# Order of VectorE's two jobs in each phase of a graph layer: dense comparisons ahead of the tables of gathered tiles

### Which function is being tuned?

```python
e = relu(bn(edge_attr @ ee_w1 + ee_b1, ee_g1, ee_bb1)) @ ee_w2 + ee_b2
h = h + segment_sum(e, dst, N)
neigh = segment_sum(h[src], dst, N)
z = h + neigh
z = relu(bn(z @ mlp_w1 + mlp_b1, mlp_g1, mlp_bb1))
z = relu(bn(z @ mlp_w2 + mlp_b2, mlp_g2, mlp_bb2))
out = layernorm(x + z)
```

### What was edited?

In each phase `match_set` for the next unit is issued before the two calls of `make_onehot` and not after them. Apart from that, GpSimd resets the DMA state of the stage's semaphores at the beginning of every round, the first included, and SyncE waits at the end of the stage for the three weight loads that it has issued.

```diff
                 def _(pool):
+                    pool.dma_reset(range(min(s.num for s in unit_sems), max(s.num for s in unit_sems) + 1))
                     for s in unit_sems:
                         pool.sem_clear(s)
...
                         sp.dma_start(t, a[n]).then_inc(weights_back, 16)
+                    sp.wait_ge(weights_back, 16 * 3)
...
                             if c == 3 and not opening:
                                 add_dense(s - 1, 1 - v)
+                            if not last:
+                                match_set(*after, c)
                             if c < len(LISTS) - 1 and not opening:
                                 for q in range(PIECES_AT[c + 1], PIECES_AT[c + 2]):
                                     make_onehot(*before, q)
                             if c == len(LISTS) - 1:
                                 for q in range(PIECES_AT[1]):
                                     make_onehot(turn, v, q)
-                            if not last:
-                                match_set(*after, c)
-
```

### Where does the old version spend its time?

One profiled execution on the slowest core, in us unless ns is written; L12 is line 12 of the kernel. 1 busy time (PEld: TensorE's weight loads), 2 busy tenths in 40 slices (PEclk: granted clock), 3 DMA queues, 4 the chain that ended last, 5 costly groups with the idle time before them and its releaser, 6 DMA issues. The chain is left out here.

```text
span 2034.2 us, 57924 instructions
## 1 busy us (share of the span) xinstructions
PE 1777.3 (87%) x18791; PEld 1689.7 (83%) x18791; DVE 1481.9 (73%) x3178; ACT 1028.9 (51%) x3069; POOL 1342.9 (66%) x1326
## 2 busy tenths in 40 slices
PE   7699999999995319989989989989989989989876
PEld 7699999999992119989989989989989989989725
DVE  4499999999995466766766767767767767767476
ACT  0122222222222226666666666666666666666576
POOL 4388888888880045676766766767677767767405
PEclk9799999999997759999999999999999999999988
DMA  9433333333326742333333333333333333333206
GB/s 251 116 104 103 103 105 106 105 106 104 103 83 172 228 130 77 98 101 98 100 99 99 100 101 96 101 100 98 98 101 100 102 96 100 101 97 100 69 21 232
DMA packets 144068, 223.99 MB, mean 110 GB/s; under 512 B 50411, under 2 KB 92527, under 8 KB 143978
## 3 DMA queue, kind: packets, MB, share of 16 engines
q0 software_dynamic: 41904, 113.70, 19.1%
q1 hardware_dynamic: 99441, 109.17, 18.7%
q10 hardware_dynamic: 2689, 0.70, 0.2%
HBM read 201.31 MB, written 22.16 MB: 110 GB/s over the span
## 5 line engine op out<-in xcount | busy, mean ns | idle before, releaser
L1046 POOL DMA_INDIRECT near_rounded<-h_scratch,near x848 | 802.3, 946 | 375.5 <-issue 232.5
L1157 ACT CAST near_rounded<-ps 128x250 fp32r<-128x250 f32 (+1 forms) x2650 | 764.9, 388 | 397.9 <-PE ps L1066 244.1
L1087 PE MATMUL ps<-h_split,near_rounded 128*128 128x256 f32 x5194 | 725.9, 286 | 0.5 <-ACT near_rounded L1157 0.5
L1087 PEld LDWEIGHTS ps<-h_split,near_rounded 128*128 128x128 f32 x5194 | 652.7, 189 | 0.9 <-ACT near_rounded L1157 0.9
L1185 DVE TENSOR_SCALAR near<-ps,near 128x123 int32<-128x123 f32 x1325 | 437.6, 397 | 1.7 <-DMA near<-dense_scratch 1.5
L1066 PE MATMUL ps<-near 128*128 128x100 fp8e4 (+1 forms) x6625 | 333.4, 207 | 110.2 <-DVE near L1187 109.9
L1197 DVE TENSOR_TENSOR near_rounded<-ps,near 128x224 fp32r<-128x224 f32 x424 | 163.7, 387 | 349.7 <-PE ps L1099 349.7
L597 PE MATMUL ps<-edge 128*128 128x96 f32 x3328 | 414.6, 278 | 0.0
L1066 PEld LDWEIGHTS ps<-near 128*128 128x128 fp8e4 x6625 | 306.2, 98 | 126.1 <-issue 119.7
L597 PEld LDWEIGHTS ps<-edge 128*128 128x128 f32 x3328 | 389.2, 192 | 0.0
L539 ACT ACTIVATE early<-early 128x512 fp32r<-128x512 f32 x208 | 145.1, 720 | 385.2 <-DMA early<-in_edges_t 364.9
(11 more groups left out here) (168 smaller groups left out, 949.1 us busy)
## 6 DMA issues: line engine op xcount, KB each, us to landing
early<-in_edges_t SPq DMA_DIRECT2D x416, 128.0 KB, 2.6
near_rounded<-h_scratch,near POOLq DMA_INDIRECT x848
edge<-in_edges SPq DMA_DIRECT2D x26, 512.0 KB, 5.2
h_scratch<-h_split SPq DMA_DIRECT2D x24, 512.0 KB, 3.4
edge<-in_x_t SPq DMA_DIRECT2D x24, 256.0 KB, 3.5
late<-in_x_t SPq DMA_DIRECT2D x24, 256.0 KB, 3.7
out<-late SPq DMA_DIRECT2D x24, 256.0 KB, 2.8
near<-dense_scratch SPq DMA_DIRECT2D x53, 37.5 KB
```

Of the source, the lines that this page charges most:

```text
L1046: pool.indirect_dma_start(near_rows[:, t, :].bitcast(F32), None, h_dram, bass.IndirectOffsetOnAxis(ap=idx[:, v, t:t + 1], axis=0)).then_in ...
L1087: mm = pe.matmul(dense_sums[v], counts[half][:, j - first - half * HALF, :], h_split[:, j * ROW:(j + 1) * ROW], start=(opening and j == 0) ...
L1157: act.copy(counts[half][:, 0:blocks, k * SET * SLOTS:(k + 1) * SET * SLOTS].rearrange("p b (t w) -> p b t w", w=SLOTS), ps[:, LIST_BANKS[k ...
```

### How long did it take before?

| | before |
|---|---|
| time, median of 3 runs | 2036.4 us (2033.24 to 2041.13) |
| profiled execution, time / span | 2036.03 us / 2034.2 us |
| busy over the whole span | PE 1777.3, DVE 1481.9, POOL 1342.9, ACT 1028.9 us |
| busy from 1000 to 1850 us (in the loop over units) | PE 778.95, DVE 598.33, POOL 592.67, ACT 564.92 us of 850 |
| granted TensorE clock from 1000 to 1850 us | 1.00 |

### What did the forecast say?

TensorE was taken to pace the loop over units, with GpSimd's gathers (20.0 us a unit) the close next bound. 2036 - 91 (wait removed) + 5 (GpSimd falling behind and reset) = 1950 us, between 1940 and 1972.

### Faster or slower?

New time over old: 0.9589, so faster.

| | before | after |
|---|---|---|
| time, median of 4 runs | 2036.79 us (2033.24 to 2041.13) | 1953.21 us (1952.0 to 1955.04) |
| span of the profiled execution | 2034.2 us | 1951.9 us |

The ratio of the times is 0.9589, with a 95% interval from 0.9569 to 0.961. The kernel is 83.6 us faster; 1950 us was forecast.

A forecast was written before the change was run, and what follows sets the result against it.

The forecast's parts named there:

- The main cause: Unit boundary: VectorE's last comparisons stand behind a table awaiting a buffer; put first, they end about 2 us before TensorE's need.
- The tables: VectorE's tables move back at most 2.4 us, but each is needed about 4 us later; none should stop TensorE.
- The strongest way to slower: Tables, now last in each phase, come late for TensorE's sums, say 2.3 us a unit: 2062 us; chance of slower 0.03.
- The removed wait: TensorE's wait at a unit's first lists goes: 1.79 us each, 91 us over 51 unit boundaries.
- GpSimd's share: GpSimd's gathers fall behind by 0.1 to 0.5 us a unit, mostly absorbed by running ahead; 0 to 15 us allowed.
- the reset: Added reset of the stage's semaphores on GpSimd: a few us allowed, for which no row has a price.

The follow-up runs named there:

- the new order alone: Kernel before with match_set ahead of make_onehot in all five phases, without the reset and the wait for weight loads: 1951.3 us, ratio 0.9573.

### Why was the prediction right, and where its terms were off?

**The main cause, forecast and shown.** VectorE worked through its instructions in the order of the program. In the last phase of a unit a table of gathered tiles waited 1.83 to 1.87 us for TensorE to release a buffer, and the last set of comparisons, which TensorE needed for the next unit's first lists and which had all its inputs, stood behind that table. TensorE's records show a wait of 1.79 us for it at each of 51 unit boundaries. The forecast was that with the comparisons first the last set ends about 2 us before TensorE needs it, and that the wait goes. After the change the set ended at 1215.79 us and the lists started at 1217.78, 1.99 us later, with no wait. With only that one table moved behind the set, and everything else as before, the kernel took 1951.86 us, against 2036.89 before and 1953.21 with the full change. With everything changed except the last phase it took 2036.78 us. The Trainium skill ("Trainium Architecture — The Big Picture", section "Inside one NeuronCore") says that each engine has its own instruction stream and meets the others only through semaphores. The trace agrees: moving one 0.39 us instruction within VectorE's stream changed TensorE's wait from 1.79 us to none.

**The tables come late enough, and don't hurt.** The forecast held that a table made later in its phase still comes in time, since TensorE needs it a phase later. After the change no wait of TensorE for a table shows between 900 and 1770 us. The strongest way to slower, late tables at 2.3 us a unit, didn't occur.

**The removed wait was undersized.** The forecast took 1.79 us from the wait's records and 51 x 1.79 = 91 us. A unit in fact went from 21.68 to 19.74 us while TensorE was the bound, which is 1.94 us, or 99 us for 51. The records' idle time in front of the lists reads 0.15 us short because the recorded ends of matmuls are modelled: from the start of the last packing to the start of the lists it is 3.13 us before (1215.00 to 1218.13) and 1.19 us after (1216.59 to 1217.78), while that packing is recorded as 1.35 us long in both, 0.16 us into the lists that follow it after. The distance between equal instructions a unit apart doesn't have that fault.

**GpSimd's share was undersized, because its lead absorbed none of it.** The forecast was that GpSimd falls behind by 0.1 to 0.5 us a unit, that its lead absorbs most of that, and that 0 to 15 us are left, with 5 us for it and the reset together in the sum. The loss a unit was right: sixteen gathers take 20.05 us and TensorE's work 19.74, so GpSimd loses 0.31 us. The lead lasted until 1530 us. From there 14 units ran at GpSimd's pace, which cost 14 x 0.31 = 4.3 us, and in the whole stage TensorE waited 12.4 us for gathered rows, nearly all of it at the end and 11.5 more than before. Together that is 15.8 us, and 51 units at 0.31 us are 15.8 us too: the lead only put the price off. At the end TensorE needs the last unit's rows with no other work in between, and even in the kernel before it waited 0.90 us for the last of them, so there was no slack to use up.

The gathers ran without a stop from 787.18 to 1828.34 us: they set the length of the stage from its second unit on, though TensorE showed no wait for most of it. With two of a unit's sixteen gathers left out the kernel took 1937.21 us, 14 under the 1951.3 of the new order alone, timed beside it, and 16 under the full change's 1953.21, and TensorE no longer waited for rows. The DMA share was 0.38 in a unit after the change, which speaks for the issue of the gathers and not their transfer as the limit; no run separates the two. The Trainium skill ("DMA: Bandwidth & Descriptors", section "SWDGE vs HWDGE vs iDMA") says that for DMAs issued from GpSimd, indirect ones too, software on GpSimd computes the descriptors. The trace is in keeping with that, as a gather keeps GpSimd busy for 0.95 us and the next starts 1.25 us after it; what GpSimd does in that time no run shows.

**The reset costs nothing that shows.** A few us were allowed for it. The first gather of the stage started at 709.87 us with it; without it, at 709.39 in the kernel before and at 711.04 with the new order alone. With the new order alone the time was 1951.3 us (1949.15 to 1951.87), 1.9 us under the full change's 1953.21 (1952.0 to 1955.04), which was timed apart from it. That difference is one of the gathers' pace, 1.250 against 1.253 us, and the kernel with the reset and the last phase put back had 1.250 as well.

**The sum again, with measured terms:** 99 us gained, less 4.3 and 11.5 given back, is 83 us; the spans differ by 82.3. Three smaller terms are not in it and nearly cancel: the kernel before lost 1.7 us in one unit of 23.35 us, and after the change the first lists start 0.6 us later and the part behind the stage takes 1.2 us longer. That the forecast of 1950 us came so close is partly luck: the two terms that were off, 8 us too little gain and 11 us too little given back, nearly cancel.

### What carries over to other kernels?

In an engine's program, look for an instruction with a wait that often isn't met, and at what stands behind it: work whose inputs are ready and for which the pacing engine waits belongs ahead of it, and moving a single such instruction can be the whole gain. Price the wait from the distance between equal instructions one loop turn apart, not only from the idle time in the records. Before counting the gain for every turn, compute the next engine's own period, issue gaps included. Don't count on its lead: ask whether the work at the end needs that lead, since then each turn's loss is paid in full. Here a busy share of 70% in the loop (592.67 of 850 us) hid an engine with under 2 us of slack in 21.68. A further table buffer would be another way to take the wait away; it wasn't tried.

### What did the runs show of the hardware that wasn't expected?

GpSimd's gathers had no extra cost at the turn of a unit or of the loop: the gap there reads 0.30 us after the change, as between any two gathers, so that sixteen take 20.05 us, and the loss is 0.31 us a unit and not the 0.5 that the forecast allowed for at most.

TensorE was busy through whole units at 19.75 of 19.75 us with the granted clock at 1.00 there. With the gaps of before the clock was 1.00 as well, but for one place: behind the wait of 1.87 us at 826 us, on the windows view,

```profile
826.00:831.00 5.00, 4.56 (x41) 4.59 (x42) 0.50 (x2) 2.45 (x8) 1.42 (x2) 0.66 0.26 75
```

the granted clock was 0.66, between the levels of 1.2 and 2.4 GHz, and that unit took 23.35 us where its neighbours took 21.65. With the last phase put back the same unit took 23.34 us; after the change the clock stayed at 1.00 from 820 to 850 us. Why the other boundaries, with waits of about 1.79 us, kept 1.00 isn't shown.
